# Moving two x2 operations of a state-space and expert kernel from VectorE to GpSimd, with a new order of products, bx and prologue

## The edit

Six parts. In the slots of the expert, the transposes of the normed x2 start at step 27 instead of 25, and all first four h1 products come ahead of dbc. On Pool instead of DVE: the product of p1 with g (p2) and the sum with x (p3); the statistics of x2 stay on DVE but come eight steps behind the out product instead of four, and what follows them moves likewise. The bx of the next unit's first pair is made ahead of the last pair of scans instead of behind it. In the prologue, ScalarE makes one tap of the first convolution out of PSUM in place of a DVE operation, the eviction of xrT comes ahead of the scaling of xn, both brep loads are issued ahead of the first delta widenings, and the first two scans come ahead of the second bx.

```diff
--- before.py
+++ after.py
@@ -115,7 +115,7 @@
                 + conv + [(("f1", c, m), 2, 30) for m in range(MF)] + [(("dbc", head), 4, 41)]
                 + [(("f2", c, 0), 5, 44), (("dl", head, 0), 1, 44), (("f2", c, 1), 5, 44), (("dl", head, 1), 1, 44)])
     if head is None:
-        return (dl[2:] + rows_out + z + [(("tr2", post, d), 1, 25) for d in range(DT)] + [(("wi", post, m), 2, 25) for m in range(DT)]
+        return (dl[2:] + rows_out + z + [(("tr2", post, d), 1, 27) for d in range(DT)] + [(("wi", post, m), 2, 25) for m in range(DT)]
                 + [(("h1", post, m), 2, 27) for m in range(4)] + [(("h2a", post, h), 5, 38) for h in range(2)]
                 + [(("h1", post, m), 2, 44) for m in range(4, 8)] + [(("h2b", post, 0), 6, 50)])
     if near(s):
@@ -141,11 +141,12 @@
     if post is None:
         return out + [conv[3]] + dbc + heads
     h1 = [(("h1", post, m), 2, 27) for m in range(4)] + [(("h1", post, m), 2, 44) for m in range(4, 8)]
-    out += [(("tr2", post, d), 1, 25) for d in range(DT)] + [conv[3]] + [(("wi", post, m), 2, 25) for m in range(DT)]
-    return out + h1[:2] + dbc + h1[2:4] + heads + [(("h2a", post, h), 5, 38) for h in range(2)] + h1[4:]
+    out += [(("tr2", post, d), 1, 27) for d in range(DT)] + [conv[3]] + [(("wi", post, m), 2, 25) for m in range(DT)]
+    return out + h1[:4] + dbc + heads + [(("h2a", post, h), 5, 38) for h in range(2)] + h1[4:]
 
 
 ACT_LAG = 3
+X2_STEP = 8
 BURST = 2.3
 PROLOGUE = ([("trr", 0, d) for d in range(DT)] + [("x", 0, m) for m in range(ET)] + [("cv", 0, ET - 1), ("dbc", 0)]
             + [("dl", 0, m) for m in range(2)] + [("trn", 0, d) for d in range(DT)])
@@ -401,7 +402,7 @@
         shift_ok, rnn_set = sem("shift_ok"), sem("rnn_set")
         q_mul, q_ok, x2_mul, ln2_two, bias_half = sem("q_mul"), sem("q_ok"), sem("x2_mul"), sem("ln2_two"), sem("bias_half")
         ln1_neg, ln2_neg = sem("ln1_neg"), sem("ln2_neg")
-        conv_ok, xc_first = sem("conv_ok"), sem("xc_first")
+        conv_ok, tap_ok, xc_first = sem("conv_ok"), sem("tap_ok"), sem("xc_first")
         late_tanh, back_hi, back_lo, back_last = sem("late_tanh"), sem("back_hi"), sem("back_lo"), sem("back_last")
         hi_tr, hi_mul, hi_ok = sem("hi_tr"), sem("hi_mul"), sem("hi_ok")
         again_tr, again_mul, again_ok, again_out = sem("again_tr"), sem("again_mul"), sem("again_ok"), sem("again_out")
@@ -715,7 +716,8 @@
             store_bc(0)
             for h in range(2):
                 load_b(0, h)
-                widen_delta(h)
+            widen_delta(0)
+            widen_delta(1)
             for h in range(2):
                 load_c(0, h)
             widen_delta(2)
@@ -1122,7 +1124,7 @@
 
             def hist(unit):
                 if unit == 1:
-                    act.wait_ge(conv_ok, (ET - 1) * KC)
+                    act.wait_ge(tap_ok, (ET - 1) * (KC - 1))
                     job_ready(act, ("cv", 0, ET - 1))
                 elif unit:
                     for m in (ET - 2, ET - 1):
@@ -1329,7 +1331,7 @@
                 if early_norm(s) is not None:
                     yield from ms_norm(early_norm(s), 30)
                 if post is not None:
-                    yield from ln2_apply(post, end(s, ("out", s - 1, 1), 4 + 9))
+                    yield from ln2_apply(post, end(s, ("out", s - 1, 1), X2_STEP + 7))
 
             def exp_(s, i):
                 g = NG * s + i
@@ -1342,23 +1344,30 @@
             wait(act, "setup", N_CLEARED)
             wait(act, "ln1_nb", 1)
             scale_rows(p2, p3, sm[:, 5, :], sm[:, 7, :], "ln1_ok")
-            wait(act, "ln1_nb", 2)
-            scale_rows(xn[:, 0], p3, sm[:, 1, :], sm[:, 6, :], "ln1_ok")
             act.wait_ge(w_in[0], 16 * 2)
             for d in range(DT):
                 evict(("trr", 0, d))
+            wait(act, "ln1_nb", 2)
+            scale_rows(xn[:, 0], p3, sm[:, 1, :], sm[:, 6, :], "ln1_ok")
             act.wait_ge(acol_in, 16)
             act.activation(acol[:].rearrange("p l q -> p (l q)"), acol[:].rearrange("p l q -> p (l q)"), ACT.Exp).then_inc(S["acol_ok"], 1)
 
             def first_silu(m):
                 own = xc[:, xslot(0, m), :]
-                act.wait_ge(conv_ok, KC * (m + 1))
+                act.wait_ge(tap_ok, (KC - 1) * (m + 1))
                 act.activation(own, own, ACT.Silu).then_inc(xc_first, 1)
 
+            def last_tap(m):
+                act.activation(xc[:, xslot(0, m), :], bank_of(("x", 0, m)), ACT.Identity, bias=vec("conv_b", m),
+                               scale=vec("conv_w", KC * m + KC - 1)).then_inc(conv_ok, 1)
+
+            last_tap(0)
             evict(("x", 0, 0))
             load_set(SILU)
+            last_tap(1)
             evict(("x", 0, 1))
             first_silu(0)
+            last_tap(2)
             evict(("x", 0, 2))
             evict(("x", 0, 3))
             for m in (1, 2):
@@ -1513,22 +1522,15 @@
                         job_ready(dve, ("trn", c, d))
                     add_out(xn[:, c % 2], unit, h)
 
-            def second_sum(s, c, at):
+            def second_sum(s, c):
                 unit = slot_of(1, c)
                 for h in range(2):
                     yield end(s, ("out", unit, h))
                     dve.wait_ge(px1_in, 16 * (c + 1))
                     add_out(p1, unit, h)
-                yield at
-                dve.wait_ge(pg_in, 16 * (c + 1))
-                all_taken(dve, [("out", unit, h) for h in range(2)])
-                dve.tensor_tensor(p1[:], p1[:], p2[:], ALU.mult).then_inc(S["yg_ok"], 1)
 
             def third_sum(c, at):
                 yield at
-                dve.wait_ge(px_in, 16 * (c + 1))
-                wait(dve, "yg_ok", c + 1)
-                dve.tensor_tensor(p1[:], p1[:], p3[:], ALU.add).then_inc(S["x2_ok"], 1)
                 wait(dve, "x2_ok", c + 1)
                 wait(dve, "ln2_nb", c)
                 for t in range(NT):
@@ -1548,8 +1550,8 @@
                 if early_norm(s) is not None:
                     yield from ms_root(early_norm(s), 30)
                 if post is not None:
-                    yield from second_sum(s, post, end(s, ("out", s - 1, 1), 2))
-                    yield from third_sum(post, end(s, ("out", s - 1, 1), 4))
+                    yield from second_sum(s, post)
+                    yield from third_sum(post, end(s, ("out", s - 1, 1), X2_STEP))
 
             dve.memset(carry[:], 0.0).then_inc(S["setup"], 1)
             dve.memset(xraw[:], 0.0).then_inc(S["setup"], 1)
@@ -1560,11 +1562,13 @@
             for m in range(ET - 1):
                 job_taken(dve, ("x", 0, m))
                 own = xc[:, xslot(0, m), :]
-                dve.tensor_scalar(own, xc0[:, m, 0:TC], vec("conv_w", KC * m), vec("conv_b", m), ALU.mult, ALU.add).then_inc(conv_ok, 1)
-                for k in range(1, KC):
-                    dve.wait_ge(conv_ok, KC * m + k)
+                for k in range(KC - 1):
+                    if k:
+                        dve.wait_ge(tap_ok, (KC - 1) * m + k)
+                    else:
+                        dve.wait_ge(conv_ok, m + 1)
                     dve.scalar_tensor_tensor(out=own, in0=xc0[:, m, k:k + TC], scalar=vec("conv_w", KC * m + k), in1=own, op0=ALU.mult,
-                                             op1=ALU.add).then_inc(conv_ok, 1)
+                                             op1=ALU.add).then_inc(tap_ok, 1)
             wait(dve, "acol_ok", 1)
             dve.tensor_scalar(acol[:], acol[:], -1.0, None, ALU.mult).then_inc(S["setup"], 1)
             dve.wait_ge(w_in[0], 16 * 2)
@@ -1580,16 +1584,16 @@
             for s in range(NU):
                 lanes = [pace(gates(s)), pace(rest(s))]
                 for p in range(NP):
-                    if p + 1 < NP:
+                    if NP * s + p + 1 < NP * NU and (s or p):
                         bx_pair(NP * s + p + 1)
                     scan(s, 2 * p)
                     scan(s, 2 * p + 1)
+                    if s == 0 and p == 0:
+                        bx_pair(1)
                     for upto in lanes:
                         upto(2 * p + 1)
                 for upto in lanes:
                     upto(NG)
-                if s + 1 < NU:
-                    bx_pair(NP * (s + 1))
             gate(ET * NU - 1)
             last, unit = NCH - 1, NU - 1
             dve.wait_ge(q_ok, 1)
@@ -1849,7 +1853,16 @@
                     yield 32
                     root(10, 9, "ms_eps", "ms_pow", ms_count(early_norm(s)) + 1)
                 if post is not None:
-                    yield end(s, ("out", s - 1, 1), 9)
+                    yield end(s, ("out", s - 1, 1), 2)
+                    pool.wait_ge(pg_in, 16 * (post + 1))
+                    for h in range(2):
+                        job_taken(pool, ("out", s - 1, h))
+                    pool.tensor_tensor(p1[:], p1[:], p2[:], ALU.mult).then_inc(S["yg_ok"], 1)
+                    yield end(s, ("out", s - 1, 1), 5)
+                    pool.wait_ge(px_in, 16 * (post + 1))
```

(3 more changed lines are left out.)

## The program it belongs to

```python
x = L0_attn_x                                # 4096 tokens x 256, float32
xn = layernorm(x)
s = two mamba blocks on xn                   # state 16, inner width 512, conv 4
g = silu(expert 1 of the L0 ffn on xn)       # relu, 256 -> 512 -> 256
x = x + s * g                                # this is x2
xn = layernorm(x)
s = rnn: h = tanh(xt Wi^T + bi + h Wh^T + bh)  # along the tokens of a sequence
g = silu(ffn of 8 experts on xn)             # gelu, 256 -> 1024 -> 256, 512 tokens each
x = x + s * g

# a mamba block, per layer:
xn = x * rsqrt(mean(x * x) + EPS) * norm_w
xc, z = split(xn Win^T)
xc = silu(causal_conv4(xc) + conv_b)
dt, B, C = split(xc Wx^T)
delta = softplus(dt Wdt^T + bdt)
h[t] = exp(delta * A) * h[t-1] + (delta * xc) * B
out = ((h . C) + Dp * xc) * silu(z) Wout^T   # added to x
```

## The kernel as it stood

| quantity | value |
|---|---|
| time, median of 3 runs | 2143.48 us (2142.7 to 2153.29) |
| the profiled execution, its own time | 2144.36 us |
| its span | 2142.6 us |
| DVE busy | 1973.3 us, 92% of the span |
| PE busy | 1801.3 us, 84% |
| POOL busy | 1517.5 us, 71% |
| ACT busy | 1406.1 us, 66% |
| mean granted TensorE clock | 0.936 |

### Profiler output for the unedited kernel

How to read it: one execution, slowest core, us unless ns; L and a number is a source line. 1 busy time by engine, 2 the same in 40 slices (tenths; PEclk the granted TensorE clock), 3 DMA queues, 4 the chain that set the end, 5 groups by cost and what they waited for, 6 DMA issues and landing times. The chain is left out here.

```text
span 2142.6 us, 24878 instructions
## 1 busy us (share of the span) xinstructions
PE 1801.3 (84%) x6554; PEld 866.9 (40%) x6554; DVE 1973.3 (92%) x1939; ACT 1406.1 (66%) x2166; POOL 1517.5 (71%) x1273
## 2 busy tenths in 40 slices
PE   5897868888897889889897889979897888776796
PEld 2443333434443343434344334434443344233475
DVE  4999999998999999998999999999999989999756
ACT  5767657667676767767776777767677676746431
POOL 1778787877778777776877768877778777687500
PEclk9998989999999999999999999999999998978998
DMA  5133232524336232443435242353335332144242
GB/s 181 30 84 106 79 98 67 148 76 120 91 86 178 79 113 65 120 144 87 134 82 158 70 142 69 92 167 94 109 76 169 73 81 73 36 144 134 92 162 99
DMA packets 110791, 225.47 MB, mean 105 GB/s; under 512 B 10478, under 2 KB 30702, under 8 KB 108860
## 3 DMA queue, kind: packets, MB, share of 16 engines
q1 hardware_dynamic: 110652, 223.88, 37.0%
HBM read 131.04 MB, written 25.69 MB: 73 GB/s over the span
## 5 line engine op out<-in xcount | busy, mean ns | idle before, releaser
L1467 DVE TENSOR_TENSOR_SCAN ring<-PA,carry,bx 128x512 f32<-128x512 f32 x1024 | 1261.2, 1276 | 75.5 <-ACT PA L1339 66.6
L1786 POOL TENSOR_TENSOR ring<-ring,crep 128x1024 f32<-128x1024 f32 x512 | 1208.6, 2361 | 40.9
L1339 ACT ACTIVATE PA<-dx,acol 128x512 f32<-128x512 f32 x1024 | 691.8, 687 | 474.8 <-DVE ring L1467 455.6
L1455 DVE TENSOR_TENSOR bx<-UX,brep 128x1024 f32<-128x1024 f32 x512 | 619.4, 1212 | 15.2 <-PE UX L909 12.5
L1783 POOL COPY carry<-ring 128x2 f32<-128x2 f32 x512 | 108.0, 211 | 345.7 <-DVE ring L1467 341.7
L909 PE MATMUL UX<-u,sel 128*128 128x512 f32 x512 | 279.0, 628 | 61.9 <-POOL u L1774 34.8
L921 PE MATMUL PY<-ring,gather 128*32 128x512 f32 x2048 | 268.3, 645 | 63.5 <-POOL ring L1786 63.5
L816 PE MATMUL PD<-xc,cdiag 128*128 128x512 f32 x488 | 231.8, 609 | 22.1 <-ACT xc L1241 18.2
L827 PE MATMUL PD<-w,hid 128*128 128x256 f32 x704 | 182.7, 398 | 0.0
L909 PEld LDWEIGHTS UX<-u,sel 128*128 128x128 f32 x512 | 93.6, 198 | 201.1 <-issue 158.9
L816 PE MATMUL PD<-xT,w 128*128 128x512 f32 x352 | 164.1, 600 | 10.3 <-ACT gb L1291 4.9
(11 more groups left out here) (159 smaller groups left out, 1694.6 us busy)
## 6 DMA issues: line engine op xcount, KB each, us to landing
dx<-delta SPq DMA_DIRECT2D x256, 256.0 KB, 3.7
brep<-bc_d SPq DMA_DIRECT2D x64, 256.0 KB, 3.2
crep<-bc_d SPq DMA_DIRECT2D x64, 256.0 KB, 3.1
cdiag<-in_cdiag SPq DMA_DIRECT2D x14, 1024.0 KB, 6.7
p<-in_L_attn_x SPq DMA_DIRECT2D x16, 512.0 KB, 6.4
w<-in_h1w SPq DMA_DIRECT2D x16, 512.0 KB, 5.0
w<-in_h2w SPq DMA_DIRECT2D x16, 512.0 KB, 6.1
winx<-in_winT SPq DMA_DIRECT2D x14, 512.0 KB, 4.8
```

The source lines that it names most:

```text
L1339: act.activation(PA[:, g % 3, :], dx[:, k % 3, :], ACT.Exp, scale=acol[:, layer(s), i:i + 1]).then_inc(S["a_ok"], 1)
L1455: dve.tensor_tensor(bx[:, pair % 3], UX[:, k % 2, :].unsqueeze(1).broadcast_to([P, 2, TC]), brep[:, h:h + 2, :], ALU.mult).then_inc(S["bx_ ...
L1467: dve.tensor_tensor_scan(ring[:, g % RING, :], PA[:, g % 3, :], bx[:, g // 2 % 3, g % 2, :], carry[:, layer(s), i:i + 1], ALU.mult, ALU.ad ...
L1786: pool.tensor_tensor(ring[:, g:g + 2, :], ring[:, g:g + 2, :], crep[:, h:h + 2, :], ALU.mult).then_inc(S["mul"], 1)
```

## A guess before measuring

DVE was taken to bound the kernel in the steady stretch: 2143.5 - 17.2 (work off DVE) + 1.5 (Pool's load) - 2.5 (prologue) = 2125.3 us. It predicted 2126 us, range 2116 to 2137.

## On the chip

Change in run time: -2.5%.

| kernel | median us of four executions | range | ratio to the kernel before | 95% interval |
|---|---|---|---|---|
| before | 2143.86 | 2142.70 to 2153.29 | | |
| changed | 2092.91 | 2089.63 to 2094.90 | 0.9751 | 0.9721 to 0.9782 |

The change takes 51 us off, where the forecast was 18 us and the range ended at 2116 us.

The account below looks back on a forecast made before the run.

Parts of the forecast that it names:

- DVE bounds the kernel and removed work comes off nearly one for one: Steady stretch: work taken off DVE shortens the kernel nearly one for one; two operations over seven chunks, 17.2 us.
- Pool's load costs 1.5 us: Seven chunks: Pool's two added operations, about 2.35 us each, delay it briefly, mostly covered by ring slots; 1.5 us charged.
- the reordered products move only waits and count zero: Expert products in their new order: they only move waits for ScalarE; counted zero.
- the later statistics count zero: Statistics of x2 made later: they only move waits for ScalarE; counted zero.
- the place of bx at the edge of a unit adds no work and counts zero: bx made ahead of the unit's last pair of scans: adds no work; counted zero.
- the prologue brings 2.5 us: Prologue: earlier xrT about 1 us, convolution taps on ScalarE 0.2, earlier first scans about 2, partly taken back; together 2.5 us.

## Review

### Why the prediction was wrong

**The main cause.** The kernel became 51 us faster because about 32 us in which DVE waited, mostly for ScalarE, went together with 17 us of DVE work, and the prediction counted only the work. Two parts that it had booked as zero hold most of that waiting: with the old order of the expert's products put back alone the changed kernel took 14.0 us more, and with only the statistics moved later the kernel before took 16.0 us less. The moved parts of the schedule together were worth more than the two operations that it priced. Of its idle time within the slots DVE lost 32.1 us (87.6 to 55.6 us, up to step 55 of the last slot), of that 26.6 us in the six expert slots (3 to 13, odd).

**That DVE bounds the kernel and removed work comes off nearly one for one: right.** With the statistics moved but both operations kept on DVE the kernel took 2130.2 us, and with them on Pool too 2115.2 us: 15.0 us for 14 operations of 1.22 us, 17.2 us. The slots alone show 16.6 us.

**That Pool's load costs 1.5 us: of no weight, and its size is not settled.** Pool took 2.36 us for each operation. The 15.0 us above are 2.2 us short of the removed 17.2 us, less than the spread of these runs, so a cost of 1.5 us cannot be told from none; but DVE's waits for the sums that free the ring, where it was expected, fell from 7.9 to 4.8 us. Before, 14 of Pool's 512 carry copies took 1.10 us, as many as DVE had of the two operations in the slots, and so they did with only the statistics moved; with both operations on Pool all 512 take about 0.19 us. DVE no longer has an operation with two SBUF inputs there. The Trainium skill, SBUF — State Buffer, section "SBUF: two separate sides", says that a DVE operation with two SBUF inputs and a GpSimd operation that reads SBUF lock each other out for a whole instruction; this trace agrees.

**That the reordered products move only waits and count zero: the step that failed first.** Moving waits was the gain. DVE takes its exponentials from ScalarE through three buffers, and two pieces of ScalarE's work, harmless apart, stood together: a softplus of 2.4 us and a gelu with its table loads of 4.5 us. With the old order alone put back into the changed kernel it took 14.0 us more, and DVE's stop in each of six slots went from 0.6 back to 2.9 us. With the new order alone the old kernel was 21.0 us faster. The idle rows of the scan had 54.3 us of such waits over the steady part in plain view, and the forecast used them only as a proof that DVE was busy, not as a sum that the change could lower. The Trainium skill, ScalarE: Activation LUTs, section "What ACT_TABLE_LOAD costs", gives 1283 ns for a load, as measured here (1.28 us), and 1380 ns of drain beside it for each switch. In this trace the gelu starts 1.29 us after its load does, so no drain is seen, and the measurement decides.

**That the later statistics count zero: failed as well.** The statistics alone, four steps later, with what follows them two steps later, brought 16.0 us. What the trace shows of it: before, the x2 sum and the statistics stood together, 2.9 us of DVE work ahead of a bx, while ScalarE had filled its buffers and waited 3.92 us with its silu burst right behind:

```profile
936.30 1.23 DVE L1531 TENSOR_TENSOR p<-p 128x1024 f32<-128x1024 f32 x1
937.56 1.41 DVE L1535 BATCH_NORM_STATS2 st<-p 128x6 f32<-128x256 f32 x4
...
941.63 0.69 ACT L1339 ACTIVATE PA<-dx,acol 128x512 f32<-128x512 f32 x1 [3.92 <-DVE ring L1467]
942.35 1.28 ACT L1113 ACT_TABLE_LOAD   x1
```

In the changed kernel the statistics run inside that burst:

```profile
913.61 1.28 ACT L1115 ACT_TABLE_LOAD   x1
914.90 1.91 ACT L1158 ACTIVATE zs<-zs 128x2048 f32<-128x2048 f32 x1
...
917.38 1.38 DVE L1537 BATCH_NORM_STATS2 st<-p 128x6 f32<-128x256 f32 x4
```

The stop that this fills is 0.28 us per slot, so less than 2 us in all. Most of the 16 us lies in slots that had been longer than their like: with the statistics later, slots 4 and 6 went from 121.1 to 118.4 us, and slots 3, 5, 7 and 11 from 128.1 to between 125.1 and 126.2, while slots 9 and 13, at 125.4 before, hardly moved (125.1). In the four long ones DVE had waited 1.55 us at steps 32 to 39, against 0.6 us in slots 9 and 13 and in all six with the statistics later. Slot 7 before:

```profile
973.91 2.46 DVE L1467 TENSOR_TENSOR_SCAN ring<-PA,carry,bx 128x512 f32<-128x512 f32 x2 [0.83 <-PE PY L921]
```

With the statistics out of its way ScalarE's silu burst begins 34.0 us after the slot's first scan instead of 35.7 us, and the convolution's matmuls 44.4 instead of 46.5 us, so TensorE is done with them sooner. That this is what ended the longer wait is argued and not shown. The last slot, where the seventh chunk has its expert, lost 2.0 us too (DVE's longest stop, 7.8 us, is 4.5 us there), but the tail gave 2.0 us back. Which of the three moves did it, the statistics, Pool's root or the transposes, stays open. It is not the fourth: with both operations on Pool, putting ScalarE's scaling of the rows back at its old step changed nothing (2112.8 against 2115.2 us).

**That the place of bx at the edge of a unit adds no work and counts zero: true of the work, wrong of the time.** With that bx put back behind the scans the changed kernel took 6.7 us more, 5.0 us of it in the six expert slots. It is DVE work that needs nothing from ScalarE's exponentials, and it now runs while ScalarE is away.

**That the prologue brings 2.5 us: too much.** 0.8 us are left at step 4 of the first slot. The first scan starts 1.97 us earlier, but ScalarE now ended last: it evicted xT at 42.65 us, after a wait of 2.35 us for TensorE, before the first exponential at 43.13 us (42.73 us before the change), and the second and third bx followed the first two scans together. This term was read from the two traces and not run by itself.

**The sum.** The two operations on Pool with the later statistics, alone on the kernel before, brought 29.4 us; the order 14.0 and the place of bx 6.7 us, both as put back in the changed kernel. That makes 50.1 us of the 51.0, and the prologue's 0.8 us would make it 50.9. It closes only in this way of measuring: with the 21.0 us of the order on the kernel before it would be 57.9, so the parts overlap by some 7 us. The tail gave something back: from the last scan's start to the end it took 126.1 us against 124.4, which was not followed up.

### What to carry to other kernels

Where a bound engine is fed by another through a few buffers, list the feeder's longest stretches away from the feed, with what stands back to back in them, and set the bound engine's idle rows against them: a change of order that splits such a stretch, or puts work of the bound engine inside it, is worth the idle time that it removes, not zero. A group of idle time that is small as a share of the span (54 us of 1,750 here) can still be three times the work that a change removes. Price moved work in two terms, the instruction and the waits around its old and new place.

### What the runs showed of the hardware

Slots of the same work, in one and the same execution, took 2.7 us more or less in step with the clock granted to TensorE. In the kernel before, the same four-matmul stretch of the convolution follows the same stop of 3.04 us in slot 7 and in slot 9:

```profile
953.21 3.45 PE L816 MATMUL PD<-xc,cdiag 128*128 128x512 f32 x4 [3.04 <-ACT xc L1241]
...
1199.69 1.96 PE L816 MATMUL PD<-xc,cdiag 128*128 128x512 f32 x4 [3.04 <-ACT xc L1241]
```

The table of windows over both, and over 24 to 35 us after the first scan of slots 4, 8 and 10 (columns: length; busy us of PE, PEld, DVE, ACT, POOL, with instructions; granted clock, DMA share, GB/s):

```profile
953.00:956.60 3.60, 3.39 (x5) 1.61 (x6) 3.60 (x4) 1.98 (x5) 2.33 (x2) 0.55 0.00 0
1199.60:1203.20 3.60, 3.51 (x8) 1.62 (x9) 3.60 (x4) 1.99 (x4) 2.44 (x2) 1.00 0.02 5
...
560.30:571.30 11.00, 8.26 (x13) 3.19 (x12) 9.68 (x9) 7.05 (x14) 9.67 (x9) 0.69 0.50 146
1058.70:1069.70 11.00, 8.25 (x36) 3.17 (x35) 11.00 (x11) 9.85 (x17) 9.70 (x9) 1.00 0.66 190
1302.50:1313.50 11.00, 8.26 (x22) 3.31 (x24) 10.35 (x10) 8.40 (x16) 9.67 (x9) 0.84 0.51 146
```

After the stop TensorE ran at 1.2 GHz (a granted clock near 0.5) in slot 7 and at 2.4 GHz in slot 9, and slot 7 took 128.1 us against 125.4. In slots 4, 10 and 8 the mean clock of the stretch was 0.69, 0.84 and 1.00, and the slots took 121.1, 119.8 and 118.4 us. The same holds in the traces of all eight kernels: of their 40 slots 4, 6, 8, 10 and 12, the 20 with a clock of 1.00 over this stretch took 118.4 us, the 17 with 0.84 took 119.5 to 119.8 us, and the three with 0.69 took 121.1 us. In slot 4 DVE waits for the product of u that TensorE makes for bx:

```profile
571.99 1.23 DVE L1455 TENSOR_TENSOR bx<-UX,brep 128x1024 f32<-128x1024 f32 x1 [2.01 <-PE UX L909]
```

So TensorE, busy 84% of the span and hardly seen in DVE's waits, was still what slots waited for where its clock was low. Whole executions of the kernel before differ in the same sense: of 15 the shortest, 2139.3 us, had a mean clock of 0.939 and the longest, 2149.8 us, one of 0.932. A low clock costs nothing where there is slack, though. With the statistics later, the convolution's four matmuls ran below the full clock in five of the six expert slots, and DVE's wait at steps 32 to 39 was 0.6 us in all six.

No run here steers that clock, so how much of each part's gain is due to it stays open. The whole kernel before spent 275 us of its span at the lower level, the changed one 223 us; but the kernel with the statistics later spent 288 us there and was still 16 us faster than the kernel before.
